# Inverting the last softmax sums in two steps, and another order of copies and transpositions at the end of attention

## What was changed

The inversion becomes a reciprocal of the eight sums per row and a copy that repeats them sixteen times. ScalarE, not VectorE, copies the first half of unit 7's transposed probabilities. VectorE inverts before both divisions. TensorE transposes the output of both query tiles ahead of the last weighing of values, and the projection of the last two units comes last, so that it ends the accumulation of tile 1 instead of starting it.

```diff
+        probsum, rsum = sb("probsum", [P, DIRECT, HG]), sb("rsum", [P, DIRECT, HG])
...
                 if u >= 1:
                     half1(u - 1)
+            act.wait_ge(s_pt0, UNITS - 1)
+            half0(UNITS - 1)
             half1(UNITS - 1)
...
             def invert_sums():
                 dve.wait_ge(s_exp, 2 * UNITS)
-                dve.reciprocal(rspread[:, :, :, :], probsum[:, :, :].rearrange("p d j -> p j d").unsqueeze(3)
-                               .to_broadcast([P, HG, DIRECT, VW // DIRECT])).then_inc(s_rspread, 1)
+                dve.reciprocal(rsum[:, :, :], probsum[:, :, :]).then_inc(s_rsum, 1)
+                dve.wait_ge(s_rsum, 1)
+                dve.tensor_copy(rspread[:, :, :, :], rsum[:, :, :].rearrange("p d j -> p j d").unsqueeze(3)
+                                .to_broadcast([P, HG, DIRECT, VW // DIRECT])).then_inc(s_rspread, 1)
...
             copy_ov(1)
-            divide(0)
             invert_sums()
-            half0(UNITS - 1)
-            divide(1)
+            for qt in range(QT):
+                divide(qt)
             divide_direct()
...
                 return pe.matmul(wo_bank[qt][:, 0:P], oT[:, qt * P:(qt + 1) * P], w4[:, 3, :],
-                                 start=qt == 0, stop=True)
+                                 start=True, stop=qt == 0)
...
                 pe.wait_ge(s_od, 1)
-                return pe.matmul(wo_bank[1][:, 0:P], odiv[:, :], wo_sb[:, :], start=True, stop=False)
+                return pe.matmul(wo_bank[1][:, 0:P], odiv[:, :], wo_sb[:, :], start=False, stop=True)
...
             transpose_ov(0)
-            for half in range(2):
-                transpose_probs(UNITS - 1, half)
+            transpose_probs(UNITS - 1, 0)
             transpose_ov(1)
-            transpose_o(0)
+            transpose_probs(UNITS - 1, 1)
             weigh_values(UNITS - 2)
             spread_inverses()
+            for qt in range(QT):
+                transpose_o(qt)
             weigh_values(UNITS - 1)
             pe.wait_ge(s_wo_in, 16 * (1 + HG))
             project_out(0).then_inc(s_wo, 1)
-            transpose_o(1)
-            project_direct()
-            project_out(1).then_inc(s_wo, 1)
+            project_out(1)
+            project_direct().then_inc(s_wo, 1)
```

More of the change, by code:

```diff
@@ L88, in program @@
         vaug = sb("vaug", [P, QT, HEADS, VW])
-        probsum = sb("probsum", [P, DIRECT, HG])
+        probsum, rsum = sb("probsum", [P, DIRECT, HG]), sb("rsum", [P, DIRECT, HG])
         rspread = sb("rspread", [P, HG, DIRECT, VW // DIRECT])
@@ L163, in program @@
         s_ov, s_ovt, s_rden, s_onat = sem("ov_copied"), sem("ov_transposed"), sem("rden_made"), sem("onat_made")
-        s_spread_r, s_inv, s_od = sem("inverses_spread"), sem("inverses_copied"), sem("last_units_divided")
+        s_rsum, s_spread_r, s_inv, s_od = (sem("last_sums_inverted"), sem("inverses_spread"), sem("inverses_copied"),
+                                           sem("last_units_divided"))
         s_ot, s_oT0, s_oT1 = sem("o_transposed"), sem("oT_copied_first"), sem("oT_copied_second")
```

## The computation

```python
x = x + attention(layernorm(x), ctx, ctx, mask, wq, bq, wk, bk, wv, bv, wo, bo)   # 16 heads, DK = 8
def experts(x):
    weights = softmax over the two highest of x @ router_w, 0 for the others       # E = 4
    hidden = silu(x @ gate_w[e] + gate_b[e]) * (x @ up_w[e] + up_b[e])             # 2730 columns
    return sum over e of weights[e] * (hidden @ down_w[e] + down_b[e])
x = x + experts(layernorm(x))
```

## Baseline

| What | Before |
| --- | --- |
| median of 3 runs | 143.66 us |
| lowest to highest | 143.15 to 144.16 us |
| the profiled execution's own time | 143.56 us |
| its span, slowest core | 141.7 us |
| spans of cores 0 to 3, clock granted to TensorE | 140.8 to 141.7 us, 0.872 to 0.879 |
| spans of cores 4 to 7, clock | 133.0 to 133.4 us, 0.976 to 0.979 |
| TensorE busy (PE) | 134.4 us, 95% |
| TensorE weight loads (PEld) | 126.6 us, 89% |
| VectorE busy (DVE) | 100.0 us, 71% |
| ScalarE busy (ACT) | 115.5 us, 81% |
| GpSimd busy (POOL) | 100.0 us, 71% |

### One profiled run, no edit

How to read it: one execution, slowest core, us unless ns; L and a number is a source line. 1 busy time by engine, 2 the same in 40 slices (tenths; PEclk the granted TensorE clock), 3 DMA queues, 4 the chain that set the end, 5 groups by cost and what they waited for, 6 DMA issues and landing times.

```text
span 141.7 us, 3178 instructions; the slowest of 8 cores (133.0 to 141.7 us)
## 1 busy us (share of the span) xinstructions
PE 134.4 (95%) x1079; PEld 126.6 (89%) x1079; DVE 100.0 (71%) x272; ACT 115.5 (81%) x248; POOL 100.0 (71%) x81
## 2 busy tenths in 40 slices
PE   7897899998999999999999999999999999999991
PEld 5575687775999999999999999999999999999990
DVE  0499999986388965866565787677656766866682
ACT  4469999956799979998989799989888989897650
POOL 4447799973199997697868687978776888777200
PEclk9999999999999888888888888888888888888899
DMA  5549940442036777463997554646564646000001
GB/s 93 145 104 273 225 163 0 123 124 93 0 108 137 209 207 193 141 199 43 228 304 216 160 176 148 196 135 190 141 208 127 196 140 199 0 0 0 0 5 37
DMA packets 8792, 19.08 MB, mean 135 GB/s; under 512 B 1216, under 2 KB 3016, under 8 KB 8776
## 3 DMA queue, kind: packets, MB, share of 16 engines
q1 hardware_dynamic: 8776, 18.87, 47.3%
HBM read 18.73 MB, written 0.14 MB: 133 GB/s over the span
## 4 chain that ended last, share of the span: by engine, by line
PE 84%; DVE 8%; DMA 3%; POOL 1%; issue 1%; SPq 1%; ACT 0%; ACTq 0%
PE bank L900 16%; PE bank L903 16%; PE bank L901 16%; PE bank L920 8%; PE bank L927 8%; PE bank L921 8%; PE bank L788 4%; PE bank L808 3%; DMA ctx_sb<-in_ctxT 3%; PE bank L776 2%; DVE qkpack L471 2%; DVE bank L524 2%; POOL qhead L201 1%; DVE rspread L562 1%; PE bank L833 1%
## 5 line engine op out<-in xcount | busy, mean ns | idle before, releaser
L296 POOL TENSOR_TENSOR wlo<-wraw,whi 128x768 fp32r<-128x768 f32 (+1 forms) x44 | 80.7, 1834 | 21.8 <-ACT whi L432 21.1
L672 DVE SCALAR_TENSOR_TENSOR bank<-bank,wbias,gact 128x256 f32<-128x256 f32 x84 | 37.3, 488 | 30.4 <-ACT gact L410 30.1
L900 PE MATMUL bank<-xhi,whi 128*128 128x256 f32 x172 | 52.1, 303 | 0.0
L903 PE MATMUL bank<-xlo,whi 128*128 128x256 f32 x172 | 52.1, 303 | 0.0
L901 PE MATMUL bank<-xhi,wlo 128*128 128x256 f32 x172 | 52.0, 302 | 0.0
L410 ACT ACTIVATE gact<-bank,wbias 128x256 f32<-128x256 f32 x88 | 37.3, 479 | 12.4 <-PE bank L903 12.4
L900 PEld LDWEIGHTS bank<-xhi,whi 128*128 128x128 f32 x172 | 37.3, 217 | 0.1
L903 PEld LDWEIGHTS bank<-xlo,whi 128*128 128x128 f32 x172 | 37.4, 217 | 0.0
L901 PEld LDWEIGHTS bank<-xhi,wlo 128*128 128x128 f32 x172 | 37.3, 217 | 0.0
L432 ACT ACTIVATE whi<-wraw 128x768 fp32r<-128x768 f32 (+1 forms) x41 | 34.9, 851 | 0.0
L689 DVE TENSOR_TENSOR hlo<-bank,hhi 128x512 fp32r<-128x512 f32 x40 | 27.3, 683 | 0.2
(11 more groups left out here) (120 smaller groups left out, 131.4 us busy)
## 6 DMA issues: line engine op xcount, KB each, us to landing
wraw<-in_wpair SPq DMA_DIRECT2D x40, 384.0 KB, 3.4
wraw<-in_wlast SPq DMA_DIRECT2D x4, 320.0 KB, 2.8
mixb<-shares SPq DMA_DIRECT2D x1, 512.0 KB, 5.8
mask_sb<-in_mask SPq DMA_DIRECT2D x2, 128.0 KB, 3.5
x<-in_x SPq DMA_DIRECT2D x1, 128.0 KB, 2.7
w<-in_wts SPq DMA_DIRECT2D x1, 128.0 KB, 3.3
ctx_sb<-in_ctxT SPq DMA_DIRECT2D x1, 128.0 KB, 4.0
w<-in_wts SPq DMA_DIRECT2D x2, 64.0 KB, 3.4
```

Source lines behind the costliest of these rows:

```text
L296: pool.tensor_tensor(lo[:, 0:w], raw[:, 0:w], hi[:, 0:w].bitcast(F32), ALU.subtract).then_inc(s_w, 1)
L672: ins = dve.scalar_tensor_tensor(out=dst, in0=src, scalar=bias, in1=gate, op0=ALU.add, op1=ALU.mult)
L900: pe.matmul(dst, hi, xhi[:, :], start=True, stop=False)
L903: return pe.matmul(dst, hi, xlo[:, :], start=False, stop=True)
```

## Timing with the edit

Change in run time: +0.75%.

The change made the kernel slower: the median of 22 runs is 144.61 us (143.95 to 146.02), against 143.69 us (142.88 to 145.58) for 22 runs of the kernel before. The ratio is 1.0075, with a 95% interval of 1.0052 to 1.0098, so the loss is 0.7 to 1.4 us. The forecast was 143.3 us in a range of 142.6 to 144.1.

What follows compares the result with a forecast made beforehand. The prediction took the critical core's chain of waits through VectorE at the end of attention (28 to 33 us) as the bound: 0.2 us plus about 0.15, roughly 0.35 off 143.66, gave 143.3 us, range 142.6 to 144.1.

Steps and rivals of the forecast that it cites:

- The inversion in two steps takes 0.6 us.: End of attention, VectorE: reciprocal of eight sums and 128x128 copy, with their handover, put at 0.6 us, about 28.9 to 29.5.
- The two divisions take about 0.65 and 0.45 us.: After the inversion: division 0 takes 0.65 us, smaller division 1 about 0.45; the second output tile is ready near 30.6.
- ScalarE's two copies for unit 7 end near 30.6, as early as the second division.: End of attention: ScalarE, free at 29.30 us after unit 6, makes two copies of 0.66 us, ending near 30.6.
- The last weighing follows the second division (30.6) by a handover, at about 30.7.: End of attention, TensorE: the last weighing of values starts at about 30.7 us instead of 30.89, after a handover.
- The last weighing starts 0.2 us earlier, and what lies behind it is 0.15 us shorter, 0.35 in all.: Weighing 0.2 us earlier; output transposition and its copy no longer precede the last projection, about 0.15 more; roughly 0.35 in all.
- The saving is passed on by a full TensorE, neither amplified nor lost much.: Behind the changed path TensorE is full (9.97 of 10 us), so roughly 0.35 us saved should reach the end nearly whole.
- The strongest way to slower: the copy costs what the repeated reciprocal cost, and TensorE, which now waits for both divisions, brings 144.1 us.: End of attention: sixteenfold copy costs 0.86 us, the last weighing starts at about 31.3, and the kernel takes about 144.1 us.

## Review

### Why the prediction was wrong

The forecast was a gain of about 0.35 us; the kernel lost 0.7 to 1.4 us. The loss comes from one instruction. With the change, VectorE's copy that repeats the eight inverted sums sixteen times, SBUF to SBUF, takes 1.68 us on the slowest core, because it waits for a subtraction that GpSimd began 0.2 us earlier and that has nothing to do with it. With the subtraction held back the same copy took 0.23 us; with the sums in PSUM it took 0.29 us beside the running subtraction; with the subtraction cut in two it took 0.83 us. In every case of a wait it ended 0.08 to 0.09 us behind the GpSimd instruction that was running when it began.

| Kernel | Copy or repeated reciprocal, us | Start of last weighing | Second residual addition |
| --- | --- | --- | --- |
| before | 0.94 | 2.44 | 4.50 |
| the change | 1.63 to 1.68 | 3.47 to 3.50 | 5.34 to 5.36 |
| new order, old repeated reciprocal | 0.95 | 2.49 | 4.36 |
| old order, new inversion in two steps | 1.12 to 1.15 | 2.90 to 2.94 | 4.95 to 5.00 |
| the change, subtraction in halves | 0.82 to 0.85 | 2.66 | 4.53 |
| the change, sums in PSUM | 0.29 | 2.27 | 4.14 |
| the change, GpSimd held | 0.23 | 2.27 | 4.14 |

(Starts are us behind the start of VectorE's 128x128 copy of weighed values, an event ahead of the changed work. "In halves" is GpSimd's subtraction as two instructions, "held" the subtraction started only when the copy is done.)

The steps of the prediction:

- *The inversion in two steps takes 0.6 us.* Here it failed. On the slowest core it took 1.91 us, from 28.98 to 30.89. The price came from a copy of the same size that reads PSUM (0.29 us), and was carried over to one that reads SBUF while GpSimd works. The price of the work itself was not too low: with the subtraction held back the reciprocal took 0.20 us and the copy 0.23, 0.47 from start to end. What was missing is the wait, about 1.4 us. The trace of before had the subtraction in view, from 28.80 to 30.62 on its slowest core, right across the place where the copy was to go.
- *The two divisions take about 0.65 and 0.45 us.* They took from 30.81 to 31.83, 1.02 us together, so this price was nearly right.
- *ScalarE's two copies for unit 7 end near 30.6, as early as the second division.* They ended at 30.53. That was right, and they held nothing back.
- *The last weighing follows the second division (30.6) by a handover, at about 30.7.* The time was right by luck. With the subtraction held back the second division ended 1.77 us behind the start of the 128x128 copy of weighed values (31.52 - 29.75), which is 28.45 + 1.77 = 30.2 on the core that the forecast was worked out for; yet the weighing started at 2.27 behind, which is 30.7. In between TensorE was still at work without a gap: the sum left out the rest of unit 6's weighing, the transposition of the inverses and those of both output tiles. Two errors of 0.4 us cancelled. It also means that a still cheaper inversion would not start the last weighing earlier: with the sums in PSUM the copy took 0.06 us more and the weighing started at the same 2.27.
- *The last weighing starts 0.2 us earlier, and what lies behind it is 0.15 us shorter, 0.35 in all.* Where the copy did not wait, the weighing came 2.44 - 2.27 = 0.17 us earlier and the second addition 4.50 - 4.14 = 0.36. The change as made is 0.19 us shorter behind the weighing too (5.36 - 3.49 = 1.87 against 2.06). This reckoning holds for the kernel without the wait, which is not the one that was timed.
- *The saving is passed on by a full TensorE, neither amplified nor lost much.* A loss came in its place, and within the noise it was passed on like that: 0.86 us at the second addition, 0.7 to 1.4 at the end.
- *The strongest way to slower: the copy costs what the repeated reciprocal cost, and TensorE, which now waits for both divisions, brings 144.1 us.* The path was the right one and the size about half: the copy took 1.68 us against 0.94 for the repeated reciprocal, and the time was 144.61 us. Its cause was wrong: with the subtraction held back the copy took 0.23 us with its sixteen repeats.

The Trainium skill, "SBUF — State Buffer", section "Who interferes with whom", states that VectorE and GpSimd share one pair of SBUF ports, that a VectorE copy in a mode that reads with both ports holds or awaits the pair as a whole, and that whichever engine comes second "fully blocks" until the other's instruction is over. The traces agree: the copy ended 0.08 to 0.09 us behind GpSimd's instruction, whether it took 1.68 us (the change), 1.15 (in the old order), 0.83 (the subtraction in halves) or 0.79 (one core of a repeat of the change, where the subtraction had begun 0.9 us earlier beside it). The Trainium skill, "VectorE: DVE Perf Modes", section "Why PSUM operands drop a tier", states that the two-port mode needs both SBUF ports and that an operand in PSUM rules it out. By that rule the copy out of PSUM is free of the wait and somewhat slower by itself; the traces agree, with 0.29 against 0.23 us. That these ports are the cause is the page's account; what the runs show is the wait, its end and the three ways out of it.

What stays open is small: the ratio stands for 143.69 x 0.0075 = 1.1 us, known to 0.3 either way, so whether anything is lost beyond the 0.86 us of the second addition can't be said.

### What to carry to other kernels

Before VectorE gets an SBUF-to-SBUF copy on a path that counts, look at what GpSimd runs at that time: here a copy of 0.23 us took as long as GpSimd's instruction of 1.82 us had left. If it does, keep the source in PSUM (0.06 us dearer here), let GpSimd start its piece later where it has slack, or cut its piece in two; or keep the operation that does not wait, as the repeated reciprocal was. Price an instruction by a row with the same memories and the same neighbours, not only the same size; and remember that such a wait is shown as busy time, so what gives it away is an oversized duration that ends with another engine's row.

### What the runs showed of the hardware

- A VectorE copy from SBUF to SBUF did not finish while a GpSimd subtraction from SBUF to SBUF was running, and finished 0.08 to 0.09 us behind it. The wait is for the instruction that is running, not for GpSimd's list: with two halves of 1.00 us the copy slipped in behind the first.
- A VectorE reciprocal of 128x128 with one input in SBUF was not held until the end of the same subtraction: it took 0.94 and 0.95 us, and ended up to 0.9 us before the subtraction did.
- The reciprocal paid for its repeats: 128x8 took 0.20 us and the same eight sums repeated to 128x128 took 0.95. Two sizes give an estimate of 0.75 / 120 = 6 ns for each further element of a row, while the copy of 128 elements a row took 0.23 us in all.
- The kernel before had a median of 143.69 us where its profile shows a mean clock of 0.879 on the slowest core, and of 135.4 us in another group of runs, where the cores had clocks near 1.0. In the changed kernel the starts at the end of attention, where the clock was 1.00, agreed within 0.04 us between the first profile and a repeat in a later group of runs, but for the one core where the subtraction had begun earlier; that made them the better measure of a change of 0.4 to 1 us.
